# Four of the sixteen activation transposes of the V pass are moved from TensorE to a DMA queue

### What does this kernel compute?

```python
def layer(x):   # x: 8 x 2048 x 1024, float32; 16 heads of 64
    def attn(h):
        q, k, v = h @ Wq.T, h @ Wk.T, h @ Wv.T      # split into heads
        q, k = rope(q), rope(k)
        att = softmax(q @ k.T * 64 ** -0.5)
        return (att @ v) @ Wo.T
    def ffn(h):                                     # a 1024 x 1024 product in the frequency domain
        return real(ifft(fft(h) @ (w_real + 1j * w_imag))) + bias
    x = x + layernorm(attn(layernorm(x)))
    return x + layernorm(ffn(layernorm(x)))
```

### Which lines change?

Tiles 0 to 11 of the V pass go as before. For tiles 12 to 15 SyncE waits until ScalarE has written the normed tile and issues a DMA transpose from its slot into `U0`; TensorE's transposes and VectorE's copies of these four are gone, and the projection of such a tile waits for the landing (a semaphore for each of the four slots). GpSimd's clearing of `qz` and ScalarE's loads of the edge columns, which overwrite the slots, wait for the four landings too.

```diff
--- before.py
+++ after.py
@@ -122,6 +122,8 @@
     d_wk, d_wq, d_wo, d_bias = S("d_wk"), S("d_wq"), S("d_wo"), S("d_bias")
     d_x = [S(f"d_x{i}") for i in range(NB)]
     d_id = S("d_id")
+
+    d_hT = [S(f"d_hT{i}") for i in range(NB)]
     d_xr = [S("d_xr0"), S("d_xr1")]
     d_xl = [S("d_xl0"), S("d_xl1")]
 
@@ -197,6 +199,8 @@
     psh_of = lambda g: ps0[:, 512 * (g % 2):512 * (g % 2) + 512].bitcast(BF16)
     psv_of = lambda g: (ps3, ps1, ps2)[g % 3]
 
+    NPT = NT - NB
+
     Vp = U2[:].rearrange("p (g c w j) -> p g c w j", c=NC, w=3, j=64)
 
     PT = xs[:].bitcast(BF16)[:, 4096:8192]
@@ -251,6 +255,11 @@
             xload1(g)
             if g == 0:
                 e.dma_start(out=idb[:], in_=id_h[:]).then_inc(d_id, 16)
+        for g in range(NPT, NT):
+            e.wait_ge(a_h, g + 1)
+            e.dma_start(out=U0[:].rearrange("p (c t) -> p c t", t=T)[:, :, 128 * g:128 * g + 128],
+                        in_=slot(hs, g, NB).rearrange("p (c j) -> p c j", j=128),
+                        transpose=True).then_inc(d_hT[g % NB], 16)
         for g in range(NT):
             to_rT(g, U1, g)
 
@@ -411,7 +420,9 @@
             e.tensor_scalar(x1l(n), x1l(n), sl1(nmr, ln_of(2, n)), sl1(nmr, m),
                             ALU.add, ALU.add).then_inc(g_out, 1)
             e.wait_ge(g_out, n + 1)
-        e.wait_ge(t_tr, NT)
+        e.wait_ge(t_tr, NPT)
+        for i in range(NB):
+            e.wait_ge(d_hT[i], 16)
         e.wait_ge(g_nmr, NT)
         e.wait_ge(g_const, NT + 1)
         for i in range(NB):
@@ -647,9 +658,12 @@
                 if ng == 1:
                     ins.then_inc(t_vp, 1)
         for g in range(3, NT):
-            if g + 1 < NT:
+            if g + 1 < NPT:
                 to_hT(g + 1)
-            e.wait_ge(v_hT, g + 1)
+            if g < NPT:
+                e.wait_ge(v_hT, g + 1)
+            else:
+                e.wait_ge(d_hT[g % NB], 16)
             e.wait_ge(a_vev, g - 2)
             proj(psv_of(g), g, W0).then_inc(t_vp, 1)
         e.wait_ge(d_wk, 16)
@@ -878,7 +892,8 @@
                           psh_of(g).rearrange("p (c t) -> p c t", t=128)).then_inc(v_hT, 1)
         ln_hoist(0); ln_hoist(1)
         for g in range(NT):
-            hT_out(g)
+            if g < NPT:
+                hT_out(g)
             if g + 2 < NT:
                 ln_hoist(g + 2)
         e.wait_ge(d_tab, 32)
```

### What does the profiler show before the change?

How to read it: one execution, slowest core, us unless ns; L and a number is a source line. 1 busy time by engine, 2 the same in 40 slices (tenths; PEclk the granted TensorE clock), 3 DMA queues, 4 the chain that set the end, 5 groups by cost and what they waited for, 6 DMA issues and landing times.

```text
span 848.6 us, 12790 instructions; the slowest of 8 cores (844.7 to 848.6 us)
## 1 busy us (share of the span) xinstructions
PE 805.8 (95%) x3769; PEld 346.3 (41%) x3769; DVE 505.2 (60%) x463; ACT 585.8 (69%) x608; POOL 284.4 (34%) x391
## 2 busy tenths in 40 slices
PE   0899999996999999999999999999999999999996
PEld 0455443442444344334444444444444443444442
DVE  3353679974333356556666675675665576665675
ACT  3254000001998799899888988989898898988744
POOL 3244247466620022622222333223233222342233
PEclk9999999998999999999999999999999999999998
DMA  9684897744300000160301011110102011011122
GB/s 206 143 166 102 123 194 169 135 90 111 125 1 1 1 1 1 51 100 3 74 26 37 26 38 51 38 38 25 39 26 63 25 38 38 25 39 46 42 75 100
DMA packets 61015, 55.81 MB, mean 66 GB/s; under 512 B 48019, under 2 KB 50196, under 8 KB 59924
## 3 DMA queue, kind: packets, MB, share of 16 engines
q1 hardware_dynamic: 54240, 40.41, 18.3%
q0 software_dynamic: 5552, 8.78, 7.1%
q10 hardware_dynamic: 1158, 5.80, 2.3%
HBM read 43.85 MB, written 8.39 MB: 62 GB/s over the span
## 4 chain that ended last, share of the span: by engine, by line
PE 85%; DVE 7%; DMA 4%; issue 1%; ACT 1%; POOL 1%; DVEq 0%; POOLq 0%; ACTq 0%; SPq 0%
PE psA L686 28%; PE psB L705 26%; PE psB L617 8%; PE psB L751 6%; PE psA L617 5%; PE psB L725 5%; PE psB L527 4%; DMA W<-wvt 3%; DMA U<-hr 2%; DVE hr L860 2%; DVE hr L864 2%; DVE rec L861 1%; PE psB L755 1%; PE psA L634 1%; PE psB L529 1%
## 5 line engine op out<-in xcount | busy, mean ns | idle before, releaser
L1089 ACT ACTIVATE xs<-psA 128x1024 bf16<-128x1024 f32 x512 | 515.4, 1024 | 185.6 <-PE psA L686 172.1
L914 DVE RECIPROCAL rec<-psB 64x512 f32<-64x512 f32 x63 | 211.4, 3355 | 184.1 <-PE psB L705 183.2
L686 PE MATMUL psA<-hr,U 128*128 128x512 bf16 x1024 | 306.9, 382 | 9.2 <-POOL hr L379 7.3
L705 PE MATMUL psB<-xs,U 128*128 128x512 bf16 x1024 | 305.6, 380 | 0.0
L705 PEld LDWEIGHTS psB<-xs,U 128*128 128x128 bf16 x1024 | 100.1, 98 | 122.5 <-issue 3.3
L686 PEld LDWEIGHTS psA<-hr,U 128*128 128x128 bf16 x1024 | 89.8, 97 | 146.7 <-issue 63.1
L330 POOL TENSOR_SCALAR vv<-mv 128x1 f32<-128x1 f32 x60 | 13.5, 225 | 326.5 <-DVE mv L845 325.9
L617 PE MATMUL psB<-W,U 128*128 128x512 bf16 x432 | 98.2, 384 | 0.4 <-DVE rec L861 0.4
L617 PE MATMUL psA<-W,U 128*128 128x512 bf16 x336 | 75.1, 379 | 1.7 <-DVE rec L861 1.5
L379 POOL COPY hr<-U 64x512 bf16<-64x512 bf16 x64 | 38.8, 607 | 78.3 <-PE psA L686 69.9
L725 PE MATMUL psB<-W 128*128 128x512 bf16 x192 | 64.9, 379 | 0.0
(11 more groups left out here) (151 smaller groups left out, 618.6 us busy)
## 6 DMA issues: line engine op xcount, KB each, us to landing
xs<-x SPq DMA_DIRECT2D x32, 512.0 KB, 4.5
out<-x1g SPq DMA_DIRECT2D x15, 512.0 KB, 2.7
xs<-wrm ACTq DMA_DIRECT2D x3, 1024.0 KB, 5.8
W<-wvt POOLq DMA_DIRECT2D x2, 1024.0 KB, 25.0
W<-wkpt POOLq DMA_DIRECT2D x1, 2048.0 KB, 26.5
W<-wqpt POOLq DMA_DIRECT2D x1, 2048.0 KB, 20.6
xs<-wim ACTq DMA_DIRECT2D x2, 1024.0 KB, 7.8
hr<-wim SPq DMA_DIRECT2D x2, 1024.0 KB, 4.9
```

The costliest lines, as they stand in the source:

```text
L686: ins = e.matmul(ps[:, 512 * k:512 * k + 512], U1[:, T * (h // 2) + 128 * kt:T * (h // 2) + 128 * kt + 128], qz[:, QG * (hc % NB):QG * (hc ...
L705: ins = e.matmul(pv, U2[:, o:o + 128], PT[:, 1024 * (i % NB) + 512 * k:1024 * (i % NB) + 512 * k + 512], start=(kt == 0), stop=(kt == NT - 1))
L914: e.reciprocal(rec[o:o + 64, :], pv[l:l + 64, :]).then_inc(v_rc, 1)
L1089: e.activation(slot(PT, i, NB), pss_of(i), AF.Exp, scale=0.125).then_inc(a_exp, 1)
```

### How long did it take before?

| what | value |
|---|---|
| time, median of 3 runs | 850.38 us (850.33 to 851.59) |
| the profiled execution's own time | 850.45 us |
| its span on the slowest core | 848.6 us (cores: 844.7 to 848.6) |
| TensorE busy with matmuls | 805.8 us, 95% |
| ScalarE, VectorE, GpSimd busy | 585.8, 505.2, 284.4 us |
| chain that ended last, by engine | PE 85%, DVE 7%, DMA 4% |
| DMA engines, mean share, 40 to 60 / 60 to 80 / 80 to 95 / 95 to 115 us | 0.76 / 0.70 / 0.40 / 1.00 |

### Faster or slower?

About level: a run takes 0.48% more time than it did.

The changed kernel took 854.49 us (median of 4 runs, 854.17 to 855.07) where the kernel before took 850.36 us beside it: a ratio of 1.0048, with a 95% interval of 1.0033 to 1.0063. That is 0.48% slower, about +4.1 us.

A forecast was written before the change was run, and what follows sets the result against it. TensorE was taken to set the pace; tile 12 landing at 76 us plus four projections of 3.45 us ends V 15 at 89.8 instead of 87.4 us, +2.4 us, giving 852.8 us. Predicted: 852.6 us, range 848.8 to 856.0.

The forecast's parts named there:

- Four transposes of 0.45 us are all that can be gained: V pass, tiles 12 to 15: taking their transposes off TensorE saves 1.80 us, the whole possible gain.
- Tile 12 lands a little after Wk, at about 76 us: V pass: tile 12's DMA transpose, issued no earlier than 66.3 us, lands at about 76 us; TensorE is ready at 71.8.
- the transpose that was issued into the load of Wq: Example from the kernel before: issued at 94.20 us, took 15.10 us, landed at 109.3, about when Wq did (108.6).
- Tiles 13 to 15 keep ahead of TensorE: V pass: transposes issued by about 75 us on a then idle queue should stay ahead of 3.45 us per projection.
- V 15 ends 2.4 us later and the time grows by as much, to 852.8 us: End of V pass: 89.8 us instead of 87.4; K pass and Wq load wait for it, so +2.4 us reaches the end.
- One sum for one core: V pass: a single reckoning, 76 + 4 x 3.45 = 89.8 us, stood for the whole kernel's change of +2.4 us.
- The way to the other side: V pass: tile 12's transpose lands within its 5.5 us, TensorE never waits, time 848.6 us; chance of faster 0.10.

### Why was the prediction right, and what it left out?

The cause of the slowdown is that the normed tile 12 reaches TensorE too late. (V 12 below is the projection of that tile, 16 matmuls.) Its DMA transpose is issued at 65 to 67 us into the last third of a 4 MB load of Wk, lands 7.5 to 10.3 us later, and TensorE, which is ready after about 5 us, stands still for 2.4 to 5.1 us; on six of eight cores it then runs the next projection at a lower clock, which adds 1.3 to 2.9 us. The 1.80 us of transposes that it was spared is less than that. With Wk issued some 13 us earlier the same transposes landed in 3.0 to 3.2 us, the wait and the slow projection were gone, and the time was level with the kernel before (ratio 0.9998, 0.9988 to 1.0008) where the change alone gives 1.0048.

Point by point:

- *Four transposes of 0.45 us are all that can be gained.* Right: with Wk out of the way the stretch from tile 11's transpose to the K pass fell from 22.95 to 21.17 us, by 1.78 us, on every core.
- *Tile 12 lands a little after Wk, at about 76 us, by the example of the transpose that was issued into the load of Wq.* Right as a rule of thumb: on all eight cores it landed 3.0 to 3.2 us after Wk, and V 12 began at 73.0 to 77.2 us, 75.0 us on average. The prediction did not count the two tables that GpSimd's queue holds behind Wk; tile 12 landed 0.7 to 1.1 us after the second of them, on every core. It is the load on the DMA engines and not the order in SyncE's queue, since issued from ScalarE's queue, with nothing else of its own waiting there, the transpose still took 6.8 to 9.7 us. Whether Wk, the tables or the load of the last x tile (8.5 to 10.0 us beside Wk, 3.3 to 4.6 us with Wk early) holds it most, no run tells apart. The Trainium skill, "DMA: Bandwidth & Descriptors", section "Queues, rings and completion order", says that each DMA engine takes turns, packet by packet, among the queues that have work for it. That a queue of its own gave the transpose no protection agrees; that from ScalarE's queue it moved no packet for the first 3.6 to 5.0 us, while two other queues did, does not agree with turns from its issue on, and here the measurement decides.
- *Tiles 13 to 15 keep ahead of TensorE.* Right: V 13, 14 and 15 ran without a gap.
- *V 15 ends 2.4 us later and the time grows by as much, to 852.8 us.* The direction was right, the size too small, and luck kept it from being further off: V 12 began about 1 us sooner on average than forecast. One term was missing: TensorE's clock. After the wait V 12's 16 matmuls took 6.48 us on the slowest core and 5.3 us on four others, where they take 3.6 us at full clock; the granted clock of that stretch was 0.57 on the slowest core. With matmuls put into the wait, so that TensorE stood still for at most 0.56 us, V 12 took 3.6 us on all cores, though the transpose still took 6.7 to 9.3 us. On average this term is 1.36 us: 3.52 us of wait + 1.36 - 1.80 = 3.1 us, and the mean span grew by 2.9 to 3.2 us. The Trainium skill, "TensorE: Matmul & The Clock Gate", section "What's actually happening", gives the two levels, 1.2 and 2.4 GHz, and an idle stretch as what leads to the lower; the row of 0.57 after 5.08 us of standing still agrees.
- *One sum for one core.* The time is that of the slowest of eight cores, and the wait and the clock differ between them: the stretch grew by 0.8 us on one core and by 6.3 us on another. The mean moved by about 3 us, the slowest by 4.1 us. The prediction took its rows from one core and left this spread out.
- *The way to the other side: the transpose lands within the 5.5 us that TensorE leaves it, and the time falls by 1.8 to 848.6 us.* It did not happen on any core; the shortest took 7.5 us. Even there the 848.6 us would have been too low: with the wait removed and Wk early, about 0.8 us of the 1.78 us was lost again before the end, by the mean spans (844.81 us, against 845.79 us with the early load in the kernel before). In the profiled executions most of such a loss stands in the K and Q passes, where TensorE waited for VectorE's rotation for 1.84 us on average, against 0.66 us with the early load in the kernel before.

### What carries over to other kernels?

Work moved from a busy engine to a DMA queue is paid for by what else is in flight: look up when the DMA engines are full and everything that is in flight then, the small loads behind a large one too, and find a transfer of the same kind that the trace shows under the same load, rather than its time on a quiet queue (here about 3.1 us with nothing else in flight, against 7.5 to 10.3 us). When a DMA becomes what TensorE waits for, add to the wait the work behind it at the lower clock; here that was another 40% of it on average. On a program of eight cores, take the wait from several cores, since the metric follows the worst.

### What did the runs show of the hardware that was not expected?

- How long TensorE stood still did not by itself decide whether the clock fell: after 2.71 us on core 1 the next 16 matmuls took 5.30 us, after 2.66 us on core 6 they took 3.61 us, at full clock. Of the changed kernel's waits the longest, 5.08 us, cost the most, 2.86 us; but with the transposes issued by ScalarE a wait of 2.27 us was followed by 5.30 us, one of 3.38 us by 6.44 us and one of 4.48 us by 5.25 us.
- A DMA transpose of a 128x1024 bf16 tile with no other load in flight landed within 3.0 to 3.2 us of its issue on every core; issued on either of two queues beside a large load from GpSimd's queue it took 6.7 to 10.3 us, so a queue of its own was no protection. On a queue of its own it moved its first packet only 3.6 to 5.0 us after its issue, within 0.7 us of the landing of the x tile on SyncE's queue; why so late stays open.
